# Moving a kernel's channel sums from GpSimd to VectorE, with a new order of VectorE's work

### Which function is being tuned?

```python
h = _ln(_gn(x), ln1_w, ln1_b)
q, k, v = (dwconv3x3(conv1x1(h, w), dw) for w, dw in ((wq, dwq), (wk, dwk), (wv, dwv)))
q, k, v = (t.reshape(B, 8, 24, 4096) for t in (q, k, v))
q, k = q / norm(q, axis=-1), k / norm(k, axis=-1)
attn = softmax(einsum('bndl,bnel->bnde', q, k) * scale)      # 24 x 24 for each head
out = einsum('bnde,bnel->bndl', attn, v).reshape(B, C, H, W)
return x + _ln(out, ln2_w, ln2_b)
```

### What does the change do?

All adds of z's groups and of the outputs' squares that GpSimd did in the steps are made by VectorE. GpSimd keeps only the four small powers of the group norm. VectorE's loop over the steps has a new order: the sum of `sq` of chunk d+3 is made at the end of step d and not at the start of step d+1; in odd steps the sum of z stands after the third tap, the subtraction of the mean after the fourth, and the output is finished after the sum; in even steps the sum of z and the subtraction follow the taps; the softmax of the last batch is put between the last taps of the last step. The outputs' squares are added partly by VectorE (one add of two in the tail) and partly by TensorE, which sums two tiles into the same PSUM tile. On TensorE, step 13 has an order of its own in which the v convolutions of the last chunk come earlier, and in the SOFT order `var` stands ahead of `rk`.

```diff
-SOFT = "n d0 rk var d1 at T0 d2 o0 T1 o1 c0 T2 o2 c1 c2 mo gram c3"
+SOFT = "n d0 var rk d1 at T0 d2 o0 T1 o1 c0 T2 o2 c1 c2 mo gram c3"
+    CH - 3: "d0 vo d1 T0 d2 T1 c0 c3 c1 T2 c4 c2 gram",
...
-            def sum_out(q):
...
-            def sum_g(c):
...
                 if soft:
-                    softmax(b, 0)
-                    if ln:
-                        sum_squares(d + 2)
-                    for stage in range(1, 3):
+                    for stage in range(3):
                         softmax(b, stage)
                     tap_pair(d, 0)
-                    for stage in range(3, 6):
+                    for stage in range(3, 8):
                         softmax(b, stage)
                     if ln:
                         normalise(d + 2)
-                    for stage in range(6, 8):
-                        softmax(b, stage)
                     if stats_of(d):
                         statistics(stats_of(d))
                 else:
-                    if ln:
-                        sum_squares(d + 2)
                     if gn:
                         for stage in range(1, 4):
                             group_norm((d + 3) // 4, stage)
                     if stats_of(d):
                         statistics(stats_of(d))
                     tap_pair(d, 0)
+                    if ln and odd:
+                        normalise(d + 2)
                 if gn_at(d + 1):
                     group_norm((d + 4) // 4, 0)
-                if not soft:
-                    tap_pair(d, 1)
-                    if ln:
+                for n in range(1, ROUNDS + 1):
+                    if gn and n in (1, 2):
+                        group_norm((d + 3) // 4, n + 3)
+                    if ln and not soft and not odd and n == 4:
                         normalise(d + 2)
-                for n in range(1, ROUNDS + 1):
-                    if gn and n in (2, 4):
-                        group_norm((d + 3) // 4, 3 + n // 2)
+                    if odd and n == 4:
+                        if ahead:
+                            sum_g(d + 3)
+                        if out:
+                            finish(d - 4)
+                    if odd and n == 5 and ahead:
+                        center(d + 3)
+                    if d == CH - 1 and n in (4, 5, 6):
+                        softmax(B - 1, n - 4)
                     if d == CH - 1 and n == ROUNDS:
-                        softmax(B - 1, 0)
-                    if n > 1 or soft:
-                        tap_pair(d, n)
-                if d % 2 == 0 and in_range(d + 3):
+                        for stage in (3, 4):
+                            softmax(B - 1, stage)
+                    tap_pair(d, n)
+                    if not odd and out and n in ((4, ROUNDS) if soft else (2, 3)):
+                        add_squares(d - 4, 1 if n in (2, 4) else 2)
+                if not odd and ahead:
+                    sum_g(d + 3)
                     center(d + 3)
-                if 0 <= d - 4 < CH - 6:
-                    finish(d - 4)
-                if d % 2 == 1 and in_range(d + 3):
-                    center(d + 3)
-            for stage in range(1, 6):
-                softmax(B - 1, stage)
+                if not odd and out:
+                    scale_output(d - 4)
+                if ahead:
+                    sum_squares(d + 3)
+                if not odd and out:
+                    add_residual(d - 4)
+            softmax(B - 1, 5)
             add_squares(CH - 6, 1)
             for stage in range(6, 8):
                 softmax(B - 1, stage)
             finish(CH - 6)
+            finish(CH - 5)
             add_squares(LATE_OUT, 1)
-            scale_output(CH - 5)
-            add_squares(LATE_OUT, 2)
-            add_residual(CH - 5)
             finish(CH - 4)
...
                     elif what == "ovar":
-                        if c in (CH - 6, CH - 5):
+                        if c < CH - 2:
                             sum_in_two_parts(tok)
                             continue
```

More of the change, by code:

```diff
@@ L105 @@
                                        if t[0] in ("var", "mean", "ovar", "gm", "gv", "vo", "mo")]
+CONVS = [(c, n) for what, n, c in RING if what == "c"]
 def behind(tok):
@@ L113, in conv_n, with all_conv @@
 def conv_n(c, t):
-    return 4 * c + c // 2 + t + 1
+    return CONVS.index((c, t)) + 1
+def all_conv(c):
+    return max(conv_n(c, t) for t in range(NT))
 def out_n(q, g):
@@ L355, in load_z @@
                 if c >= 4:
-                    sp.wait_ge(conv_done, conv_n(c - 2 if c % 2 else c - 3, SPLIT))
+                    sp.wait_ge(conv_done, all_conv(c - 2 if c % 2 else c - 3))
                 load_x(z[:, c % 3], c, z_in[c % 3])
@@ L367, in load_residual @@
                 elif q == LATE_OUT:
-                    sp.wait_ge(conv_done, conv_n(CH - 1, SPLIT))
+                    sp.wait_ge(conv_done, all_conv(CH - 1))
                 elif q < CH - 1 and q > LATE_OUT:
@@ L510, in _ @@
                     group_rstd((d + 3) // 4)
[L511 to L517, removed]
         @block.scalar
@@ L552, in affine @@
                         act.wait_ge(x3_in[g], 32)
-                    act.wait_ge(conv_done, conv_n(1, SPLIT))
+                    act.wait_ge(conv_done, all_conv(1))
                 else:
@@ L913, in split_tap @@
                     if m == CH // 2 - 1:
-                        dve.wait_ge(conv_done, conv_n(CH - 1, SPLIT))
+                        dve.wait_ge(conv_done, all_conv(CH - 1))
                     elif m > 1:
@@ L1070, in _ @@
                 soft, gn, ln, b = soft_at(d), gn_at(d), 3 <= d + 2 < CH, d // 4 - 1
+                ahead, out, odd = in_range(d + 3), 0 <= d - 4 < CH - 6, d % 2 == 1
                 if soft:
-                    softmax(b, 0)
-                    if ln:
-                        sum_squares(d + 2)
-                    for stage in range(1, 3):
+                    for stage in range(3):
                         softmax(b, stage)
                     tap_pair(d, 0)
-                    for stage in range(3, 6):
+                    for stage in range(3, 8):
                         softmax(b, stage)
@@ L1219, in sum_in_two_parts @@
                 pe.wait_ge(osum_half, c // 2 + 1)
-                pe.wait_ge(o_done, out_n(CH - 6, 2))
+                q = c - c % 2
+                pe.wait_ge(o_done, out_n(q, 2))
                 cols = slice(HN * (c % 2), HN * (c % 2) + HN)
-                nc.tensor.matmul(stat[:, :], mean_bd[:, :], square_of(CH - 6, 0)[:, cols], start=True, stop=False)
-                nc.tensor.matmul(stat[:, :], mean_bd[:, :], square_of(CH - 6, 2)[:, cols], start=False, stop=True).then_inc(ovar_done, 1)
+                nc.tensor.matmul(stat[:, :], mean_bd[:, :], square_of(q, 0)[:, cols], start=True, stop=False)
+                nc.tensor.matmul(stat[:, :], mean_bd[:, :], square_of(q, 2)[:, cols], start=False, stop=True).then_inc(ovar_done, 1)
             def conv(tok):
@@ L1377, in _ @@
                     elif what == "ovar":
-                        if c in (CH - 6, CH - 5):
+                        if c < CH - 2:
                             sum_in_two_parts(tok)
                             continue
-                        pe.wait_ge(osum_done, c // 2 + (c < CH - 6) + (c == CH - 1))
+                        pe.wait_ge(osum_done, c - CH // 2)
                         channel_sum(tok, square_of(c - c % 2, 0)[:, HN * (c % 2):HN * (c % 2) + HN], ovar_done)
```

### What did one profiled run look like?

How to read it: one execution, slowest core, us unless ns; L and a number is a source line. 1 busy time by engine, 2 the same in 40 slices (tenths; PEclk the granted TensorE clock), 3 DMA queues, 4 the chain that set the end, 5 groups by cost and what they waited for, 6 DMA issues and landing times.

```text
span 621.7 us, 14173 instructions
## 1 busy us (share of the span) xinstructions
PE 542.4 (87%) x5664; PEld 279.1 (45%) x5664; DVE 487.7 (78%) x543; ACT 436.0 (70%) x956; POOL 99.5 (16%) x94
## 2 busy tenths in 40 slices
PE   2889898899989989998888989998888989896882
PEld 1643455455544445354444355354454455562220
DVE  2694398888978879779978879679968489796586
ACT  1436595787775977888945988888945988882571
POOL 3000020201200503040510503040500500000000
PEclk9669899999998989999989989999979999997995
DMA  9538499679947689679939385568719465874266
GB/s 200 87 68 208 106 205 202 136 166 212 201 112 166 131 220 186 149 193 230 224 59 252 85 203 161 140 190 202 191 37 250 91 166 165 225 189 103 51 145 159
DMA packets 86440, 100.53 MB, mean 162 GB/s; under 512 B 13604, under 2 KB 63336, under 8 KB 86376
## 3 DMA queue, kind: packets, MB, share of 16 engines
q1 hardware_dynamic: 85680, 99.19, 68.9%
q10 hardware_dynamic: 696, 0.45, 0.4%
HBM read 35.11 MB, written 12.58 MB: 77 GB/s over the span
## 4 chain that ended last, share of the span: by engine, by line
PE 38%; DVE 33%; ACT 12%; issue 5%; POOL 4%; DMA 3%; SPq 2%; ACTq 0%; DVEq 0%
PE slot L1241 11%; DVE vt L895 11%; DVE vs L895 6%; PE slot L1305 5%; PE stat L1195 3%; PE gs L1285 3%; PE slot L1257 3%; POOL gsum L503 3%; PE slot L1309 3%; PE slot L1235 3%; PE slot L1273 2%; ACT Yq L639 2%; DVE z L887 2%; DVE xr L950 2%; DVE z L882 2%
## 5 line engine op out<-in xcount | busy, mean ns | idle before, releaser
L1241 PE MATMUL slot<-z,wT 64*128 64x512 f32 x768 | 181.2, 611 | 6.6 <-ACT Yq L639 3.3
L895 DVE SCALAR_TENSOR_TENSOR vt<-Yv,dw_v,vt 128x1024 f32<-128x1024 f32 x120 | 172.1, 1434 | 1.9
L1241 PEld LDWEIGHTS slot<-z,wT 64*128 64x128 f32 x768 | 72.0, 190 | 91.8 <-issue 85.9
L1257 PE MATMUL slot<-P,wdw 64*32 64x256 f32 x3072 | 98.0, 390 | 0.5 <-DMA P<-Yq 0.2
L895 DVE SCALAR_TENSOR_TENSOR vs<-Yv,dw_v,vs 128x1024 f32<-128x1024 f32 x56 | 78.7, 1406 | 5.9 <-ACT Yv L668 5.9
L503 POOL TENSOR_TENSOR gsum<-z 128x512 f32<-128x512 f32 x13 | 35.9, 2761 | 274.9 <-ACT z L558 274.9
L1257 PEld LDWEIGHTS slot<-P,wdw 64*32 64x32 f32 x3072 | 57.5, 108 | 40.1 <-issue 23.9
L679 ACT ACTIVATE acc<-acc 128x256 f32<-128x256 f32 x168 | 67.9, 424 | 0.0
L639 ACT ACTIVATE Yq<-slot,bias 128x512 f32<-128x512 f32 x96 | 60.6, 690 | 0.0
L724 ACT ACTIVATE acc<-slot 128x1024 f32<-128x1024 f32 x48 | 48.9, 1019 | 16.6 <-PE slot L1257 16.3
L1273 PE MATMUL slot<-ident,acc 128*128 128x128 f32 x384 | 52.4, 279 | 2.5 <-ACT acc L724 2.4
(11 more groups left out here) (194 smaller groups left out, 655.6 us busy)
## 6 DMA issues: line engine op xcount, KB each, us to landing
P<-Yq SPq DMA_DIRECT2D x384, 132.0 KB, 3.8
z<-in_x_dram SPq DMA_DIRECT2D x30, 384.0 KB, 5.8
xr<-in_x_dram SPq DMA_DIRECT2D x26, 384.0 KB, 7.0
xs<-in_x_dram SPq DMA_DIRECT2D x24, 384.0 KB, 5.7
out_dram<-xr SPq DMA_DIRECT2D x24, 384.0 KB, 5.8
qkT<-in_x_dram SPq DMA_DIRECT2D x4, 384.0 KB, 6.5
out_dram<-qkT SPq DMA_DIRECT2D x4, 384.0 KB, 4.2
xr<-in_x_dram SPq DMA_DIRECT2D x6, 128.0 KB, 10.9
```

The lines of the kernel that those rows point to most:

```text
L895: nc.vector.scalar_tensor_tensor(out=o, in0=src, scalar=wcol, in1=o, op0=ALU.mult, op1=ALU.add).then_inc(done if n == ROUNDS else step, 1)
L1241: last = nc.tensor.matmul(dst[:, HN * j:HN * j + HN], wT[half(j), g, 128 * t:128 * t + 128], zb[half(j), g, :], start=(g == 0), stop=(g == ...
L1257: last = nc.tensor.matmul(dst[32 * k:32 * k + 32, at:at + PX], wdw[half(h), NG * t + g, dd, :], P3[half(h), t, g, :].rearrange("p (a e) -> ...
```

### What were the times without the change?

| what | value |
|---|---|
| median of three runs | 624.59 us |
| the profiled execution's own time | 623.5 us |
| its span in the profile | 621.7 us |
| granted TensorE clock, mean | 0.945 |
| TensorE busy | 542.4 us (87%) |
| VectorE busy | 487.7 us (78%) |
| ScalarE busy | 436.0 us (70%) |
| GpSimd busy | 99.5 us (16%) |
| GpSimd: first add of `gsum` (L503) | 13 times, mean 2761 ns |
| GpSimd: second add of `gsum` (L505) | 13 times, mean 2027 ns |
| GpSimd: adds of squares (L493, L496) | 5 times each, mean 2757 and 2578 ns |
| TensorE busy from 60 to 560 us | 460 of 500 us |

### What happened to the run time?

New time over old: 1.0172, so slower.

The changed kernel takes 634.74 us (median of 4 runs, 632.80 to 637.07) against 624.29 us of the kernel before (4 runs, 622.67 to 625.16). The ratio is 1.0172, 95% interval 1.0123 to 1.0221. The profiled execution took 636.48 us, its span is 634.6 us, and its mean granted clock is 0.929.

A forecast was written before the change was run, and what follows sets the result against it. The prediction took TensorE as the busiest engine (87% of the span), with a last 60 us chain mostly through VectorE. Its terms, -7 - 5.5 - 7 + 6 = about -13 us, gave 612 us, range 600 to 626.

The forecast's parts named there:

- Sum, engine time: VectorE, whole kernel: 26 us of tap time back from GpSimd contention, 30 us of sums added, work growing about 4 us.
- Gain in the steps: TensorE in the steps: most of the 8.7 us wait (-7) and half of the 11.5 us wait (-5.5) go.
- Charge of 6 us: Even steps: TensorE stops at the mean if VectorE's sum of z, behind all taps, is late; +6 us.
- Gain of 7 us at the end: End of kernel: softmax between last taps and earlier v convolutions remove a 5.6 us wait and some short operations; -7 us.
- The way named to the other side: Seven even steps: sums of z 4 us late, 28 us of stops against 20 us gains, 632 us; slower: 0.18.

### Why was the prediction wrong?

The prediction was 612 us (600 to 626), faster with a chance of 0.70; measured were 634.7 us against 624.3 us, a ratio of 1.017.

**The main cause.** The new order of step 13 alone costs 11.7 us in the changed kernel: with the usual order there and all else kept, it takes 623.0 us. The order evacuates v of the last chunk ahead of two convolutions of q and k. ScalarE takes its work in order, and this evacuation must wait until VectorE has made the last tap of chunk 13 from the same buffer: ScalarE stands from 518.8 to 527.9 us, TensorE 8.07 us behind it, and then its next matmuls run at a granted clock of 0.53. With a tile of its own for that v, and the order kept, the kernel takes 627.3 us, so the wait for the buffer is 7.4 of the 11.7 us. The other 4.3 us stay with the order as such: the last planes of q and k are written later, and counted from the subtraction of the last mean the norms come 4.0 us later than with the usual order. TensorE also waits 4.6 us for the replication of these planes; that this wait is the reason is not shown.

**Sum, engine time.** The prediction took 26 us of taps back from the contention with GpSimd, and added 30 us of sums. The taps fell from 250.8 to 225.1 us, which is 25.7 us. VectorE's total went from 487.7 to 485.7 us, where the prediction had it grow by 4 us. The step was right, with some 6 us to spare.

**Gain in the steps, 12.5 us forecast from the waits for GpSimd's sum of z (8.7 us, counted as 7) and for the sum of squares of z (11.5 us, half counted).** Both waits went, but for 0.7 us. But new stops of TensorE of the same total came: 7.0 + 3.6 us for VectorE's sums of z, 8.8 us for the first stage of the softmax. The prediction took waits out of the list as if nothing else would end last in their place. With the 6 us that it charged against this gain, it had the steps 6.5 us faster. The changed kernel with the usual order in step 13 and with the softmax behind the last taps, which leaves little but the change in the steps, takes 625.7 us, 1.4 us more than the 624.3 us before: this step failed too.

**Charge of 6 us for sums of z that stand behind the taps in even steps.** The mechanism was there, and the size was near. In the changed kernel TensorE stands 9.5 us for such sums in four even steps, 5.9 us of it in step 0 alone and 1.2 us in each of steps 4, 8 and 12. With all of z's sums in the steps given back to GpSimd in the same new order, and the usual step 13, the kernel takes 617.9 us, 5.2 us less than with them on VectorE (4.4 us by the ratios to the kernel before). The gain of the new order was so nearly cancelled by the change of engine, which was the point of the change.

**Gain of 7 us at the end. This is the step that failed most.** It had two parts, the softmax of the last batch put between the last taps and the v convolution of the last chunk moved forward. Against the 625.7 us of the kernel without both, the changed kernel loses 9 us where the prediction had a gain of 7. The softmax between the last taps is a gain, about 2.7 us (623.0 against 625.7 us with it put back). The earlier v convolution was booked as part of the gain; it is the 11.7 us loss. The prediction asked what an early convolution lets start, and not what its evacuation waits for: the wait on the taps of two chunks earlier stood in the code, and in the trace of before those taps end at 523.4 us, while the convolution, moved forward, would have been there at about 519 us (an estimate from that trace: its convolutions start at 513.2 us, and the two that come first in the new order take 5.4 us). The end of the taps, in the kernel before:

```profile
516.82 6.56 DVE L895 SCALAR_TENSOR_TENSOR vt<-Yv,dw_v,vt 128x1024 f32<-128x1024 f32 x5
```

**The way named to the other side**, 632 us through sums of z about 4 us late in each of seven even steps, came near the time by the wrong mechanism: such sums were late in four of them and cost 5.2 us, not 28.

**Interaction.** On the kernel before, the order of step 13 costs only 1.8 us (625.7 us). VectorE's new order makes it dear in two places. It finishes output 9 (3.9 us) behind the fourth of the nine taps of chunk 13, so the last tap, and ScalarE behind it, come later. And it puts the softmax between the last taps, where VectorE stands 11.25 us for norms that the new order of step 13 has made late. With both put back and the order of step 13 kept, the kernel takes 629.4 us, 5.3 us less. With one alone put back it takes 634.3 us (the output) and 634.4 us (the softmax), no measurable gain by the medians. The traces do show one: from the subtraction of the last mean to the end it is 136.4 us in the changed kernel, 132.2 us with the output put back (ScalarE's stop shrank from 9.11 to 5.25 us), 133.2 us with the softmax, and 129.7 us with both. Why the medians of four executions don't show it is open. The stretch ahead of that point, whose instructions are the same in these kernels, took from 495.1 to 498.3 us in them, which is nearly as much as the gains themselves. The two placements are also not the whole interaction: with both put back ScalarE still stands 5.25 us, against 2.49 us on the kernel before with this order.

### What carries over to other kernels?

Before an operation is moved forward in the order of an engine, look up what its consumer waits for, above all a buffer that a third engine still reads: an in-order engine that meets such a wait early passes it on to everything behind it. Work that was cheap on an idle engine can cost more on a busy one even when the busy engine's total doesn't grow, because it then stands in a queue (here one sum, in step 0, made TensorE stand 5.9 us): ask when the result is due, and what stands ahead of it. And a change of several parts is best taken apart part by part. Here the new order with z's sums left on GpSimd and the usual step 13 takes 617.9 us against 624.3 us before (ratio 0.9907), and it went out together with one string that cost 11.7 us and a change of engine that cost 5.2 us. Last, where the executions of a kernel spread over 3 to 7 us, a stretch counted from a fixed instruction near the place can show what the whole time hides.

### What did the runs show of the hardware?

The contention of GpSimd and VectorE runs both ways. In the kernel before, an add of GpSimd that began at 302.12 us among taps took 9.55 us; the taps kept their 1.28 us at first, and the three that ran when it ended took 5.69 instead of 3.91 us. Elsewhere, where adds ran, two taps took 2.29 us each:

```profile
275.70 2.29 DVE L895 SCALAR_TENSOR_TENSOR vs<-Yv,dw_v,vs 128x1024 f32<-128x1024 f32 x1
277.91 2.29 DVE L895 SCALAR_TENSOR_TENSOR vt<-Yv,dw_v,vt 128x1024 f32<-128x1024 f32 x1
...
309.26 5.69 DVE L895 SCALAR_TENSOR_TENSOR vt<-Yv,dw_v,vt 128x1024 f32<-128x1024 f32 x3
```

In the new order, with z's sums on GpSimd, the taps had a mean of 1359 ns against 1279 ns without. The Trainium skill, page "SBUF — State Buffer", section "SBUF: two separate sides", has it that the two engines share a port pair as an exclusive lock, taken by a VectorE operation with two SBUF inputs or by GpSimd for a whole instruction; the add that stood among taps, and the taps that stood beside adds, agree with that. What was not expected is how little it weighs: the kernel with the slower taps was the faster one by 5.2 us.

A stop of TensorE can cost more than its length. Behind the stop of 8.07 us the granted clock of the next 6 us was 0.53, about the 1.2 GHz level of the two, and 24 matmuls took 5.26 instead of 2.81 us: 2.4 us on top of 8.07. Behind the shorter stop in the kernel with output 9 and the softmax both put back, the same 24 took 5.40 us; behind that of 1.47 us in the kernel before with the new order of step 13, they took 2.81 us:

```profile
522.74 5.40 PE L1224 MATMUL slot<-z,wT 64*64 64x512 f32 x24 [4.22 <-ACT Yv L637]
```
```profile
524.39 2.81 PE L1244 MATMUL slot<-z,wT 64*64 64x512 f32 x24 [1.47 <-ACT Yv L663]
```

The Trainium skill, page "TensorE: Matmul & The Clock Gate", section "What's actually happening", gives 1.2 GHz for an idle array and 2.4 GHz for a busy one, and the durations agree.
